# Conditioning chain of a four-layer diffusion block: Sign on ScalarE for the ternary weights, modulation rows through DRAM, and new instruction orders

### What is the reference?

```python
x = L0(x, cond)   # adaLN attention + MLP, causal
x = L1(x, cond)   # linear attention block
x = L2(x, cond)   # adaLN attention + MLP
x = L3(x, cond)   # ternary-weight HGRN block, below

def _weight_quant(w):
    scale = 1.0 / clip(mean(abs(w)), 1e-05)
    return clip(round(w * scale), -1, 1) / scale
def _bitlinear(x, w, nw, b=None):
    xn = x * rsqrt(mean(square(x)) + 1e-08) * nw
    return act_quant(xn) @ weight_quant(w).T + b      # act_quant: 127/max|xn|, round
# inside L3
h = _bitlinear(silu(c), wa0, na0)
h = _hgrn_mlp(h, wa1, na1, wa2, na2)
h = _rmsnorm(_bitlinear(h, wa3, na3, ba3), wr, 1e-06)
params = _bitlinear(h, wa4, na4, ba4)                 # 32 x 768
s_msa, sc_msa, g_msa, s_mlp, sc_mlp, g_mlp = split(params, 6)   # one row per sequence
mx = layernorm(x) * (1 + sc_msa) + s_msa              # needs x of L2 and params
```

### Which lines change?

The clip to -1, 0, 1 is one Sign on ScalarE instead of a GpSimd pass and a VectorE subtraction. In the chain ScalarE takes the sums of squares, both roundings, the copies of the turned rows and the reading of the first three products; VectorE keeps the weighing, the maxima and the scalar factors, and one fused operation replaces two ahead of the last product. The spread becomes a store of the 32 rows to DRAM and 32 loads, each of one row to 32 partitions. All four order strings are new and shorter by the eight spread slots.

```diff
+            sp.wait_ge(S("params_ready"), 1)
+            sp.dma_start(mods, a_mod).then_inc(S("mods_out"), 16)
+            sp.wait_ge(S("mods_out"), 16)
             for c in range(HALVES):
-                sp.wait_ge(S("gated", c), nth("gated", 1))
-            sp.dma_start(onehot, onehot_in).then_inc(S("onehot_in"), 16)
+                for q in range(SEQ):
+                    t, s = q // PER, q % PER
+                    sp.dma_start(dmod[c][T * s:T * (s + 1), t, :], mods[c * SEQ + q:c * SEQ + q + 1, :].broadcast_to([T, OUT6]))\
+                      .then_inc(S("dmod_in", c), 16)
...
                     nc.gpsimd.tensor_scalar(w3[:, at:at + n], w3[:, at:at + n], winv[:, w:w + 1], ROUND, ALU.mult, ALU.add)\
-                      .then_inc(S("w_scaled"), 1)
-                    pool.wait_ge(S("w_scaled"), i + 1)
-                    nc.gpsimd.tensor_scalar(w3[:, at:at + n], w3[:, at:at + n], ROUND + 1.0, ROUND - 1.0, ALU.min, ALU.max)\
                       .then_inc(S("w_rounded"), 1)
...
+                for i in CLIP_AT.get(slot, ()):            # ScalarE
+                    _, at, n = PIECES[i]
+                    act.wait_ge(S("w_rounded"), i + 1)
+                    nc.scalar.activation(w3q[:, at:at + n], w3[:, at:at + n], ACT.Sign, bias=C("unround"))\
+                      .then_inc(S("w_ready"), 1)
...
+                elif what == "quantise":                   # ScalarE
+                    n = args[0]
+                    width = CHAIN[n][1]
+                    act.wait_ge(S("chain_factor"), n + 1)
+                    nc.scalar.activation(a_r[:, 0:width], a_z[:, 0:width], ACT.Identity, bias=C("round")[0:B, :],
+                                         scale=a_st[:, n + (n == 4), 6:7]).then_inc(S("chain_round"), 1)
+                    act.wait_ge(S("chain_round"), n + 1)
+                    nc.scalar.activation(a_q[:, 0:width], a_r[:, 0:width], ACT.Identity, bias=C("unround")[0:B, :])\
+                      .then_inc(S("chain_q"), 1)
...
+                    nc.scalar.activation(dst, psF[0:B, P:P + w], ACT.Copy, scale=a_st[:, n, 7:8])\
+                      .then_inc(S("chain_taken"), 1)
...
-                for k in SPREAD_AT.get(slot, ()):
-                    c, t, part = k // (2 * TILES), k // 2 % TILES, k % 2
-                    act.wait_ge(S("dmod_ps"), k + 1)
-                    nc.scalar.activation(dmod[c][:, t, part * 384:(part + 1) * 384], psF[:, 0:384], ACT.Copy)\
-                      .then_inc(S("dmod_sb"), 1)
...
+            def chain_squares(k, src):
+                nc.scalar.activation(a_r[:, 0:src.shape[1]], src, ACT.Square, accum_out=a_st[:, k, 0:1])\
+                  .then_inc(S("chain_ss"), 1)
...
                 for j in (1, 4):                           # VectorE, params()
-                    v = done(V.tensor_scalar(a_y[:, j * P:(j + 1) * P], a_y[:, j * P:(j + 1) * P], 1.0, None, ALU.add))
-                after(v)
-                v = done(V.tensor_copy(pparts[0:B, :], a_y[:, 0:OUT6]))
...
-                V.tensor_copy(pparts[2 * B:3 * B, :], ptmp).then_inc(S("params_ready"), 1)
+                    last = V.tensor_scalar(a_mod[:, j * P:(j + 1) * P], a_mod[:, j * P:(j + 1) * P], 1.0, None, ALU.add)
+                last.then_inc(S("params_ready"), 1)
...
-                for i in CLIP_AT.get(slot, ()):            # VectorE
-                    _, at, n = PIECES[i]
-                    dve.wait_ge(S("w_rounded"), i + 1)
-                    V.tensor_scalar(w3q[:, at:at + n], w3[:, at:at + n], ROUND, None, ALU.subtract).then_inc(S("w_ready"), 1)
...
-                        dve.wait_ge(S("dmod_sb"), 2 * TILES * (c + 1))
+                        dve.wait_ge(S("dmod_in", c), 16 * SEQ)
...
-                for k in SPREAD_AT.get(slot, ()):          # TensorE
-                    c, t, part = k // (2 * TILES), k // 2 % TILES, k % 2
-                    pe.wait_ge(S("params_ready"), 1)
-                    pe.wait_ge(S("onehot_in"), 16)
-                    if k:
-                        pe.wait_ge(S("dmod_sb"), k)
-                    tile = c * TILES + t
-                    mm(psF[:, 0:384], onehot[:, tile * P:(tile + 1) * P], pparts[:, part * 384:(part + 1) * 384],
-                       start=True, stop=True).then_inc(S("dmod_ps"), 1)
...
-                        pe.wait_ge(S("dmod_sb"), 2 * TILES * HALVES)
+                        pe.wait_ge(S("chain_taken"), len(MULTIPLIED))
```

More of the change, by code:

```diff
@@ L112 @@
 W3_LOADS = 8
-def spread(n, slots):
-    return {s: range(n * k // len(slots), n * (k + 1) // len(slots)) for k, s in enumerate(slots)}
 def by_columns(slots):
@@ L148 @@
 MULTIPLIED = [step[1:] for step in chain_steps() if step[0] == "multiply"]
-SPREAD_FROM = 18 + len(CHAIN_AT)
-SPREAD_AT = spread(2 * TILES * HALVES, range(SPREAD_FROM, SPREAD_FROM + 8))
-SLOTS = SPREAD_FROM + 8
+SLOTS = 18 + len(CHAIN_AT)
 def product(n, i):
@@ L187 @@
 BACKGROUND = [("mods", 0), ("mods", 1)] + [("background", slot) for slot in range(SLOTS)]
[L190 to L205, removed]
@@ new lines @@
+MERGES = {"PE": ("100b100001111001b11100000110111bb00b00bb1001bb101b0101010001100bbb0111110bb001100000001010bb00111101"
+                "111011100bbb1100bbbb1b001111bbbbb0011b01bb001bbbb00010010b011bbb01b0bb11001101111000110b001001bb0001"
+                "11000001bb000011010011111001011010101100001001100111b00111110111110100000100011001000110011110000011"
+                "111111010001111000b000011111101010010000000001111100000000110011111110011111111001011111011"),
+          "DVE": ("010b011000111001b11011001b1b0000b11000100011100bbb110111010000b0b1bb0000000101bbbb1000110b01b111bb00"
+                "001011111111b1b1011bbb0bbb0110b1bbbb0001b0b0101100bbb1b01001b001bbbb1001b11011000111b00111000000001b"
+                "100b0000b1111111100b000b0011011110000000101111001111111010000111101100000110001100001110011110000111"
+                "1011101000111100111100110000110001101001100000000001101100001001101111011111111101001111111"),
+          "ACT": ("1bb110000001b11b1000010011110b1b0b00000111110011b100000bbb0111b0b00011100001001b000001111bb1b111bb11"
+                "11bb1000111000b11bbb10000bbbb1011b1000b1bb1b110001bb000b0bb0b01110bb1b1bb00101111001000b011b11000110"
+                "0000001001110001111000bb110111b10000111000000011111100111001111111000000000100100010b111111001100011"
+                "1111010001100001111111000000011111000001100000101110000001100001111111111100111001111111110"),
+          "POOL": ("00b1000b00000111100011111000000b00000011b1bbb1b11bbb101100000001b100001101111b1111b1b111100bbbb11100"
+                "0b1101100001000bbbb1111111b00bbb11bbbbbb0000010b0001bbbbb11b000111bbb1000000001000111100000000000000"
+                "11bb1100001111110010000111111bb00011111b111111110100111101110001000100111110110011001111000001000110"
+                "000b1111110111110000001011100000001101000000101111000001100111110111111111110000011111001b1")}
@@ L270, in others_pv, with build @@
     return sum(step == "pv" and c != half for step, _, c in order[:order.index(("out", use, half))])
-def build(nc, x_in, cond_in, condT_in, w0_in, w1_in, w2_in, w3_in, cols_in, rows_in, arows_in, const_in, onehot_in, out):
+def build(nc, x_in, cond_in, condT_in, w0_in, w1_in, w2_in, w3_in, cols_in, rows_in, arows_in, const_in, mods, out):
     ctx = ExitStack()
@@ L424, in build @@
         a_q = sparec[0:B, 2 * OUT6:3 * OUT6]
-        pparts = w3c[0:3 * B, 4608 - OUT6:4608]
-        ptmp = w0[0:B, 6 * P:12 * P]
         a_out = w0[0:B, 12 * P:18 * P]
@@ L434, in build @@
         wdeq = sb("wdeq", [P, len(TERN)])
-        onehot = w0[0:3 * B, 0:NTOK // 2].bitcast(BF16)
+        a_mod = w0[0:B, 0:OUT6]
         psA = [ctx.enter_context(nc.psum_tensor(f"psA{c}", [P, 512], F32)) for c in range(HALVES)]
@@ L507, in build, with chain_src @@
         TERNARY = ("wf", "wi", "wg", "wo", "wm1")
+        def chain_src(n):
+            return (a_c[:], a_out[:, 0:P], a_y[:, 0:ADA_H], a_out[:, 0:P], a_out)[n]
         block = ctx.enter_context(nc.Block())
@@ L663, in background @@
                       .then_inc(S("w_sums"), 1)
+                for i in CLIP_AT.get(slot, ()):
[3 more added lines that the diff above has]
+                      .then_inc(S("w_ready"), 1)
+                what, *args = CHAIN_AT.get(slot, ("none",))
+                if what == "measure":
+                    n = args[0]
+                    if n == 1:
+                        act.wait_ge(S("chain_taken"), product(0, 0))
+                    elif n == 3:
+                        act.wait_ge(S("chain_taken"), product(2, 0))
+                    elif n:
+                        act.wait_ge(S("chain_src"), n // 2)
+                    else:
+                        act.wait_ge(S("scondR"), 1)
+                    chain_squares(n + (n == 4), chain_src(n))
+                elif what == "rms":
+                    act.wait_ge(S("chain_taken"), product(3, CHAIN[3][3] - 1))
+                    chain_squares(4, a_y[:, 0:OUT6])
```

(65 more changed lines are left out.)

### What did one profiled run look like?

How to read it: one execution, slowest core, us unless ns; L and a number is a source line. 1 busy time by engine, 2 the same in 40 slices (tenths; PEclk the granted TensorE clock), 3 DMA queues, 4 the chain that set the end, 5 groups by cost and what they waited for, 6 DMA issues and landing times.

```text
span 299.6 us, 6799 instructions
## 1 busy us (share of the span) xinstructions
PE 195.4 (65%) x2665; PEld 113.3 (38%) x2667; DVE 222.6 (74%) x632; ACT 145.5 (49%) x331; POOL 103.3 (34%) x143
## 2 busy tenths in 40 slices
PE   0597898889893844576997477876455743337452
PEld 0464565444361733134563333422233521113241
DVE  4757534476789998799879789748785488886983
ACT  2048453776540120002563312465779865568872
POOL 8421000037687945344101141303330343242630
PEclk9999555799997565579898979999755555555957
DMA  7755572000001000000000000000000000000001
GB/s 232 323 162 165 161 190 70 0 2 0 0 6 27 0 4 2 0 0 5 2 4 2 0 2 1 1 0 0 0 2 0 1 0 1 0 0 0 21 0 53
DMA packets 4671, 10.79 MB, mean 36 GB/s; under 512 B 656, under 2 KB 2848, under 8 KB 4480
## 3 DMA queue, kind: packets, MB, share of 16 engines
q1 hardware_dynamic: 4320, 10.10, 10.8%
q10 hardware_dynamic: 288, 0.25, 0.3%
q0 software_dynamic: 32, 0.02, 0.0%
HBM read 9.84 MB, written 0.52 MB: 35 GB/s over the span
## 4 chain that ended last, share of the span: by engine, by line
DVE 32%; PE 16%; ACT 10%; issue 8%; POOL 7%; DVEq 0%; another core or an unknown queue 0%; POOLq 0%; ACTq 0%
DVE stats L837 3%; DVE w3q L1016 3%; ACT w L690 3%; DVE xn L849 2%; PE psA L1323 2%; POOL rstd L561 1%; DVE X L1158 1%; PE psB L1323 1%; DVE mx L1221 1%; PE psD L1316 1%; PE psF L1364 1%; DVE mv L840 1%; ACT kbd L761 1%; POOL rms L561 1%; DVE vbd L1272 1%
## 5 line engine op out<-in xcount | busy, mean ns | idle before, releaser
L559 POOL TENSOR_SCALAR veps<-mv 128x4 f32<-128x4 f32 x16 | 4.2, 260 | 80.3 <-DVE mv L840 80.3
L690 ACT ACTIVATE w<-vbd,const,afac 128x128 f32<-128x128 f32 x40 | 16.4, 494 | 7.5 <-DVE afac L1067 7.5
L569 POOL TENSOR_TENSOR xm<-xs,modB 128x512 f32<-128x512 f32 x10 | 11.4, 1141 | 23.7 <-DVE xs L1107 23.7
L1316 PE MATMUL psD<-const,pr 128*128 128x128 f32 x64 | 14.3, 371 | 6.9 <-ACT pr L806 6.9
L849 DVE TENSOR_SCALAR xn<-X,mv,rstd 128x128 f32<-128x128 f32 x40 | 15.5, 449 | 2.9 <-issue 2.3
L561 POOL TENSOR_TENSOR rstd<-veps,const 128x4 f32<-128x4 f32 x16 | 16.5, 1033 | 1.3
L1323 PE MATMUL psA<-const,xn 128*128 128x128 f32 x40 | 11.0, 374 | 8.4 <-DVE xn L849 8.4
L1316 PEld LDWEIGHTS psD<-const,pr 128*128 128x128 f32 x64 | 10.9, 192 | 11.7 <-ACT pr L806 9.5
L729 ACT ACTIVATE kbd<-psB,cols 128x512 f32<-128x512 f32 x8 | 5.5, 686 | 18.8 <-PE psB L1475 18.8
L1124 DVE TENSOR_REDUCE smax<-psD 128x16 f32<-128x512 f32 x8 | 5.5, 689 | 11.8 <-PE psA L1436 10.6
L715 ACT ACTIVATE pr<-sub 128x512 f32<-128x512 f32 x16 | 9.8, 626 | 9.1 <-DVE sub L1128 9.1
(11 more groups left out here) (283 smaller groups left out, 646.0 us busy)
## 6 DMA issues: line engine op xcount, KB each, us to landing
w<-w_in SPq DMA_DIRECT2D x8, 584.0 KB, 3.8
w<-w_in SPq DMA_DIRECT2D x1, 1152.0 KB, 9.8
w<-w_in SPq DMA_DIRECT2D x2, 384.0 KB, 6.4
w<-w_in SPq DMA_DIRECT2D x1, 768.0 KB, 7.1
rows<-rows_in SPq DMA_DIRECT2D x1, 768.0 KB, 8.7
X<-x_in SPq DMA_DIRECT2D x2, 256.0 KB, 4.5
out<-X SPq DMA_DIRECT2D x4, 128.0 KB, 1.9
arows<-arows_in SPq DMA_DIRECT2D x1, 504.0 KB, 7.5
```

The source lines that it names most:

```text
L569: nc.gpsimd.tensor_tensor(seqs(xm[c][:]), seqs(xs[c][:]), over_tokens(modB[:, m, :], c), ALU.add)\
L690: nc.scalar.activation(zr3[3 * c + slot][:, t * P:(t + 1) * P], z3[3 * c + slot][:, t * P:(t + 1) * P], ACT.Identity, bias=C("round"), sca ...
L1316: last = nc.tensor.transpose(bank[:, t * P:(t + 1) * P], src(t), ident)
```

### How fast was the old version?

| what | us |
|---|---|
| time, median of 3 | 300.97 (300.6 to 303.07) |
| the profiled execution: its time, its span | 301.36, 299.6 |
| busy VectorE, TensorE, ScalarE, GpSimd | 222.6, 195.4, 145.5, 103.3 |
| VectorE 80 to 100 us, 140 to 200 us | 18.61 of 20; 48.85 of 60 |
| ScalarE 80 to 100 us, 140 to 200 us | 5.91 of 20; 24.09 of 60 |
| chain on VectorE: squares, roundings, copies to a_qT, takes of products 0 to 2 | 3.4, 3.9, 1.1, 2.5 |
| first square of the chain; end of the last take; first use of dmod by half 0 and by half 1 | 117.9; 191.2; 205.5; after 215 |
| 16 spread copies: first, last | 197.8; 214.8 |
| GpSimd: clipping pass over the 17 pieces | 12.4 |
| a load of w3, 584 KB; the broadcast load of arows, 504 KB | 3.8; 7.5 |

### Did it help?

The edit saved 6.1% of the run time.

| | before | after |
|---|---|---|
| time, median of 4 and 4 | 300.79 us | 282.86 us (281.8 to 283.53) |
| ratio, 95% interval | | 0.9393 (0.9328 to 0.9458) |
| span of the profiled execution | 299.6 | 281.6 |
| busy VectorE, TensorE, ScalarE, GpSimd | 222.6, 195.4, 145.5, 103.3 | 195.6, 188.2, 157.9, 87.8 |

The kernel is 6.1% faster. VectorE is busy 27.0 us less, GpSimd 15.5 us less, ScalarE 12.4 us more.

The account below looks back on a forecast made before the run. VectorE was taken to bound the kernel between 80 and 200 us; 301 - 5.5 - 5 - 4 - 4 + 3 + 2 gave 287.5 us, predicted as 287 us, range 277 to 299, faster by over 1% at 0.79.

Parts of the forecast that it names:

- The subtractions on the chain of waits: Nine of the clip's 17 VectorE subtractions lie on the path that ended last; removing them was to save 5.5 us.
- the chain's pieces: Conditioning chain's squares, roundings, copies and takes leaving VectorE; those on the path that ended last were to save 4 us.
- The split of the parameters: VectorE's split of the parameters, 192.38 to 197.38 us, on the path that ended last; removing it was to save 5.0 us.
- the blocked spread: The spread blocks TensorE and ScalarE from 197.8 to 215 us, delaying L2's MLP; its removal was to save 4 us.
- late loads: Modulation through DRAM, a store then 32 loads of 96 KB; half 0's 1.5 MB perhaps 2 us late, a cost.
- Waits that come next once VectorE is free: Waits on dependencies that follow once VectorE is relieved were to take back about 3 us of the gain.
- The loads at the rate of the 768 KB load: Strongest slower way: broadcast loads take 17 us per half, half 1 begins L3 13 us later; about 305 us without chain gain.

### Why was the prediction right, and where its sum was not?

The time, forecast as 287 us within 277 to 299, was 282.86 us against 300.79. The main cause is the one that was forecast: VectorE's work sets the pace of the middle of the kernel, the layers L1 and L2, and the change takes 27.0 us of busy time from it (222.6 to 195.6; 25 were forecast). Two runs show it. The changed kernel with 20.8 us of dead VectorE work put back, nothing waiting for its results, took 302.63 us, as slow as the kernel before, although its orders were the new ones and its chain began as early; the chain ended 19 us later there, but VectorE waited no longer for its products, 0.8 us from 80 to 185 us in both. And with the rows sent through DRAM in the kernel before, cutting 13.8 us of VectorE work out, under the old orders, took it from 301.5 to 294.2 us. In all kernels the length of L1 and L2 together follows VectorE's busy time in them (each layer ending at the mean of the two halves' residual additions):

| kernel | L1 and L2, us | VectorE busy in them | idle |
|---|---|---|---|
| before | 126.1 | 106.7 | 19.4 |
| changed | 108.7 | 83.3 | 25.4 |
| changed, dead VectorE work put back | 129.4 | 103.9 | 25.5 |
| changed, GpSimd's second pass put back | 111.9 | 82.5 | 29.4 |
| before, rows through DRAM | 125.0 | 101.7 | 23.3 |
| the same, VectorE's moved pieces cut to one column | 116.9 | 87.6 | 29.3 |
| the same, GpSimd's second pass left out too | 117.5 | 88.7 | 28.8 |

The relief was not enough by itself: the new orders and the shorter GpSimd pass, which the forecast's sum did not have, were needed for the rest (4 and 5 below). Single terms of the sum were wrong and made up for one another, so that the sum came out within 5 us is in part luck.

1. *The subtractions on the chain of waits, 5.5 us, and the chain's pieces, 4 us.* About right in sum: with these pieces cut to one column each under the old orders the kernel was 7.4 us faster by the times, 9.7 by the ratios to the kernel before. The reading behind the first was short, though: the chain of waits of the kernel before has 13 of the 17 subtractions on it, 7.6 us, and not nine.

2. *The split of the parameters, 5.0 us, and the blocked spread, 4 us, less 2 us for late loads.* Wrong: 7 us forecast, none measured. With the 32 rows sent through DRAM and back, and nothing else changed in the kernel before, the time was 301.53 us, a ratio of 0.997 to 1.015. The split stood on the chain of waits, but right behind it VectorE waited 4.34 us for TensorE; with the split gone it waited 6.67 us for the same product, and the addition behind it came only 1.3 us earlier.

3. *Waits that come next once VectorE is free, 3 us against.* Right in kind, too small: in L1 and L2 VectorE's busy time fell by 23.4 us and the two layers by 17.4, so 6.0 us of new idle time came. From there on the load counts in full: with 20.6 us put back in these layers they grew by 20.7.

4. *The new orders had no term.* This is the step that was missing. They begin the conditioning chain at 84.6 us in place of 118.1, so that the steps around its first three products lie in L1, on the engine that was relieved there. L1 takes as long as before, 46 us by the mean of the halves, and L2 falls from 79.8 to 62.8. With VectorE's moved pieces cut to one column, the rows through DRAM and one GpSimd pass, but under the old orders, the kernel took 293.3 us. The 10.5 us from there to 282.9 are the orders and the 8.4 us of VectorE work that this kernel still had. By the table L1 and L2 were 8.8 us longer there, with 5.4 us more of VectorE's work and 3.4 us more idle time; that is a reading, since no run had the changed code under the old orders. Orders without the relief give nothing, as the dead work shows.

5. *GpSimd's pass had no term either.* Left out under the old orders it changed 294.2 to 293.3 us, not told apart. Put back under the new ones it cost 13.2 us, with VectorE's busy time as low as in the changed kernel. The new orders put the Signs ahead of L0's GELUs on ScalarE, which then waited 13.5 us for GpSimd's pieces, and 9 us of the loss lie in L0. So the early place of the Signs costs nothing only because GpSimd makes one pass.

6. *The loads at the rate of the 768 KB load, 17 us for each half*, the way to a slower kernel: it did not come. A 96 KB load landed 2.2 us after its issue, all 32 were issued in 14.7 us, and VectorE waited for neither half. Under the old orders, where the rows leave 24 us later, it waited 0.94 us for them.

### What carries over to other kernels?

Where an engine is busy nine tenths of a stretch, count what leaves it, and ask whether the orders let the others start sooner in its place: relief and order paid together here, and the early order was worth nothing without the relief. When work moves to an earlier place in another engine's order, ask what feeds it there: the Signs in L0 cost 13.2 us with a second GpSimd pass ahead of them. An item on the chain of waits is a gain only up to the next wait behind it; look at what the engine waits for right after the item before counting it. To size a load, put dead work of the same width back, or cut operations to one column and keep their waits; dead work also delays what stands behind it in the engine's order, so look at the waits of both.

### What did the runs show of the hardware that was not expected?

GpSimd fills hold VectorE. Three VectorE operations with a scalar operand, 128x512 float32 from and to SBUF, took 12.75 us beside GpSimd fills from 24.8 to 35.9 us, one of them alone 11.96 us and the other two under 0.5 us each, and 1.71 us without the fills. The Trainium skill, "SBUF — State Buffer", section "Who interferes with whom", says that a VectorE instruction in a 2-port mode, which such operations can enter, contends with GpSimd for a shared pair of ports, that whichever issues first holds the pair for its whole instruction, and that the other blocks fully; the trace agrees, by these numbers, though it does not show the mode. The kernel before has smaller delays that look the same: from 65 to 110 us, where GpSimd made both passes, the twelve normalisations took 646 ns each, and 364 ns in the changed kernel; and two subtractions of 576 columns took 1,074 ns each, where four of 768 took 691 by the mean.

```profile
L849 DVE TENSOR_SCALAR xn<-X,mv,rstd 128x128 f32<-128x128 f32 x12 | 7.0, 646 | 2.1 <-issue 2.1
L1016 DVE TENSOR_SCALAR w3q<-w 128x576 bf16<-128x576 f32 x2 | 2.1, 1074 | 0.0
```
```profile
L891 DVE TENSOR_SCALAR xn<-X,mv,rstd 128x128 f32<-128x128 f32 x12 | 3.6, 364 | 3.8 <-issue 3.8
```

The Signs cost ScalarE little more than the subtractions cost VectorE (a mean of 744 ns against 665 for the 17 pieces), and no more table loads: the kernel before has ten of 1,283 ns each, the changed one eight.
